# Four score banks late in row 0, and a second-layer tail with VectorE's last x1 and paired squares

## What was changed

From step 10 of row 0 on, the score tiles use four banks (0, 1, 2 and 5), all four tiles come ahead of the support product of the step before, and each waits for the product of its own tile. In the tail, the x1 of row 15 is worked out on VectorE in three parts with additions of held squares between them, and its two roots on GpSimd. All fifteen squares of column 14 are now in the tail: eight (even rows) are held squares with an addition of their own, ahead of x1; seven (odd rows) are accumulated in one bank with the square of column 15 of their row, with one addition for both.

```diff
@@ -25,9 +25,9 @@
 (ES, ESQ, ESK, ATT_BIAS, ATT_SCALE) = range(5)
 
 
+FOUR = 10
+
 FOLD_AT, SAVE_AT, RELEASE, TURN_AT, LIN_AT = 1, 2, 8, 9, 11
-
-HELD = 12
 
 GROUPS = [(i,) for i in range(NB)]
 
@@ -53,19 +53,28 @@
 
     beside = [[] for _ in range(STEPS + 1)]
     rest = []
-    for c in range(NB - 1):
+    for c in range(NB - 2):
         count = c + 1
         for i in range(count):
             s = NB * (c + 1) + RELEASE + (i * NB + NB - 1) // count
-            (beside[s] if s < STEPS and (c < NB - 2 or i < count - HELD) else rest).append((i, c))
-    return beside, rest + [(i, NB - 1) for i in range(NB)]
-
-
-BESIDE, TAIL = second_reads()
-
-AGAIN = [sq for some in BESIDE for sq in some] + TAIL
+            (beside[s] if s < STEPS else rest).append((i, c))
+    return beside, rest
+
+
+BESIDE, _REST = second_reads()
+
+
+HELD = [[sq] for sq in _REST] + [[(i, NB - 2)] for i in range(0, NB - 1, 2)]
+ROW_SUMS = [[(i, NB - 2), (i, NB - 1)] if i % 2 and i < NB - 1 else [(i, NB - 1)] for i in range(NB)]
+
+AGAIN = [sq for some in BESIDE for sq in some] + [sq for some in HELD + ROW_SUMS for sq in some]
 AGAIN_BEFORE = [sum(len(some) for some in BESIDE[:s]) for s in range(STEPS + 2)]
-FIRST_TAIL = len(AGAIN) - len(TAIL)
+FIRST_TAIL = AGAIN_BEFORE[STEPS + 1]
+
+SUMS = [[n] for n in range(FIRST_TAIL)]
+for _some in HELD + ROW_SUMS:
+    _n = SUMS[-1][-1] + 1
+    SUMS.append(list(range(_n, _n + len(_some))))
 
 LOADS = []
 for _s in range(STEPS):
@@ -74,8 +83,8 @@
 LOADS += [("again", n) for n in range(FIRST_TAIL, len(AGAIN))]
 PLACE = {use: n for n, use in enumerate(LOADS)}
 LAST_ADD = {}
-for _n, (_i, _c) in enumerate(AGAIN):
-    LAST_ADD[_i] = _n
+for _n, _some in enumerate(SUMS):
+    LAST_ADD[AGAIN[_some[0]][0]] = _n
 
 
 def two_layers(nc, adj_sq, x_nat, x_t, w_t, wqk_t, w1_rows, scalars, out):
@@ -121,7 +130,7 @@
             sup_t_ready fold_ready sup_saved nb_saved x1_ready ones_set first_zeroed
             xt_turned xt_ready self_added u_ready u_saved
             z_ready zz_ready r_part r_ready rn_ready y_ready ve_ready rstd_ready out_ready
-            out_stored tail_chain""".split()
+            last_norm last_norm_root last_spread last_spread_root out_stored tail_chain""".split()
         m = {n: sem(n) for n in names}
         scores_ready = [sem(f"scores_ready{t}") for t in range(T)]
         att_ready = [sem(f"att_ready{t}") for t in range(T)]
@@ -181,7 +190,9 @@
 
         def score_bank(s, t):
 
-            return sc[t % 2] if s < NB else sc[t]
+            if s < FOUR:
+                return sc[t % 2]
+            return sc[t] if s >= NB else bank[(0, 1, 2, 5)[t]]
 
 
         z_rows = h
@@ -283,8 +294,6 @@
                 for t in range(T):
                     if s >= 1:
                         pe.wait_ge(prod_ready[t], s)
-                    if s == NB and t < 2:
-                        pe.wait_ge(prod_ready[t + 2], s)
                     score(s, t)
 
             def score(s, t):
@@ -363,17 +372,18 @@
                 mm.then_inc(m["neigh_done"], 1)
 
             def again(n):
-                i, j = AGAIN[n]
-                at = PLACE["again", n]
-                pe.wait_ge(m["x1_ready"], j + 1)
-                pe.wait_ge(slot_landed[slot(at)], landed(at))
-                if n >= 1:
-                    pe.wait_ge(m["again_added"], added_before(n))
-                for t in range(T):
-                    o = D * (t % 2)
-                    mm = pe.matmul(again_acc(n)[o:o + D, :], with_one(j * T + t), ring[:, slot(at), t, :],
-                                   start=t < 2, stop=t >= 2)
-                mm.then_inc(m["again_done"], 1)
+                for at in SUMS[n]:
+                    i, j = AGAIN[at]
+                    place = PLACE["again", at]
+                    pe.wait_ge(m["x1_ready"], j + 1)
+                    pe.wait_ge(slot_landed[slot(place)], landed(place))
+                    if n >= 1 and at == SUMS[n][0]:
+                        pe.wait_ge(m["again_added"], added_before(n))
+                    for t in range(T):
+                        o = D * (t % 2)
+                        mm = pe.matmul(again_acc(n)[o:o + D, :], with_one(j * T + t), ring[:, slot(place), t, :],
+                                       start=at == SUMS[n][0] and t < 2, stop=at == SUMS[n][-1] and t >= 2)
+                    mm.then_inc(m["again_done"], 1)
 
             def fold_support(i):
                 pe.wait_ge(m["sup_t_ready"], i + 1)
@@ -436,13 +446,20 @@
                     pe.wait_ge(m["q2_ready"], 1)
                 for t in (0, 1):
                     if s >= 1:
-                        pe.wait_ge(prod_ready[t + 2], s)
+                        pe.wait_ge(prod_ready[t + 2 if s <= FOUR else t], s)
                     score(s, t)
-                if s >= 1:
+                if s >= 1 and s < FOUR:
                     support(s - 1)
                 for t in (2, 3):
-                    pe.wait_ge(prod_ready[t - 2], s + 1)
+                    if s < FOUR:
+                        pe.wait_ge(prod_ready[t - 2], s + 1)
+                    elif s == FOUR:
+                        pe.wait_ge(m["h_rows_ready"], NCH)
+                    else:
+                        pe.wait_ge(prod_ready[t], s)
                     score(s, t)
+                if s >= FOUR:
+                    support(s - 1)
                 if s + 2 < NB:
                     turn_qk(s + 2)
                 if s + 5 < NB:
@@ -470,7 +487,7 @@
             support(STEPS - 1)
             neighbours(STEPS - 1)
 
-            last = len(AGAIN) - NB
+            last = len(SUMS) - NB
             again(FIRST_TAIL)
             fold_support(NB - 1)
             for n in range(FIRST_TAIL + 1, last):
@@ -721,12 +738,12 @@
                 dve.tensor_tensor(qk32[j % 2][:, :, :, 0], tqk[j % 2], c2s, ALU.mult).then_inc(m["qk_ready"], 1)
 
             def add_again(n):
-                i = AGAIN[n][0]
+                i = AGAIN[SUMS[n][0]][0]
                 if n == 0:
                     dve.wait_ge(m["first_zeroed"], 1)
                 if i >= 1:
                     dve.wait_ge(m["nb_saved"], i)
-                dve.wait_ge(m["again_done"], n + 1)
+                dve.wait_ge(m["again_done"], SUMS[n][-1] + 1)
                 dve.tensor_tensor(nb_t[:, i, :], again_acc(n)[:, :], nb_t[:, i, :], ALU.add)\
                     .then_inc(m["again_added"], 1)
 
@@ -739,6 +756,38 @@
                     own = nb_t[o, i, :].rearrange("p (k b c) -> p k b c", b=2, c=P)[:, :, b, :]
                     ins = dve.tensor_tensor(own, own, x1_t[o, :, :], ALU.add)
                 ins.then_inc(m["self_added"], 1)
+
+            def last_norm():
+
+                dve.wait_ge(m["sup_saved"], NB)
+                dve.wait_ge(m["x1_ready"], NB - 1)
+                then(dve.tensor_tensor(wa[:, :, :], sup_n[:, :, :], sup_n[:, :, :], ALU.mult))
+                then(dve.tensor_reduce(rc[:, 6, :], wa[:, :, :], AX.X, ALU.add))
+                then(dve.scalar_tensor_tensor(out=rc[:, 5, :], in0=wa[:, :, 0], scalar=-2.0, in1=rc[:, 6, :],
+                                              op0=ALU.mult, op1=ALU.add))
+                then(dve.scalar_tensor_tensor(out=rc[:, 6, :], in0=rc[:, 5, :], scalar=-1.0, in1=rc[:, 5, :],
+                                              op0=ALU.mult, op1=ALU.max))
+                dve.tensor_scalar(rc[:, 6, :], rc[:, 6, :], 1e-8, None, ALU.max).then_inc(m["last_norm"], 1)
+
+            def last_spread():
+
+                dve.wait_ge(m["last_norm_root"], 1)
+                then(dve.tensor_tensor(wa[:, :, :], sup_n[:, :, :], spread(rc[:, 5, :]), ALU.mult))
+                dve.wait_ge(m["x_row_landed"], 16 * (NB - 2))
+                then(dve.tensor_tensor(wa[:, :, :], wa[:, :, :],
+                                       x_in[:, (NB - 1) % 2, :].rearrange("p (t d) -> p t d", d=D), ALU.add))
+                then(dve.tensor_reduce(rc[:, 0, :], wa[:, :, :], AX.X, ALU.add))
+                then(dve.tensor_scalar(rc[:, 1, :], rc[:, 0, :], 1.0 / D, None, ALU.mult))
+                then(dve.tensor_tensor(wc[:, :, :], wa[:, :, :], spread(rc[:, 1, :]), ALU.subtract))
+                then(dve.tensor_tensor(wb[:, :, :], wc[:, :, :], wc[:, :, :], ALU.mult))
+                then(dve.tensor_reduce(rc[:, 2, :], wb[:, :, :], AX.X, ALU.add))
+                dve.tensor_scalar(rc[:, 3, :], rc[:, 2, :], 1.0 / D, EPS, ALU.mult, ALU.add)\
+                    .then_inc(m["last_spread"], 1)
+
+            def last_x1():
+                dve.wait_ge(m["last_spread_root"], 1)
+                dve.tensor_tensor(x1_of(NB - 1), wc[:, :, :], spread(rc[:, 4, :]), ALU.mult)\
+                    .then_inc(m["x1_ready"], 1)
 
             def swap_queries(i):
                 o = slice(i * S, (i + 1) * S)
@@ -814,8 +863,15 @@
                     swap_queries(i + 2)
             for n in range(AGAIN_BEFORE[STEPS - 1], AGAIN_BEFORE[STEPS]):
                 add_again(n)
-            last = len(AGAIN) - NB
```

(16 more changed lines are left out.)

## The program it belongs to

```python
h = lorentz_linear(x, W, b, scale)
q = lorentz_linear(h, Wq, bq, scale_q)
k = lorentz_linear(h, Wk, bk, scale_k)
att = sigmoid((2 + 2 * (qm @ k.T)) / att_scale + att_bias)   # qm is q with its first column negated
support = (adj * att) @ h
inner = -support[:, :1] ** 2 + sum(support[:, 1:] ** 2)
x1 = layernorm(x + support / sqrt(max(abs(inner), 1e-8)))
deg = max(sum(adj, axis=1) + 1, 1)
z = concat([x1, (adj @ x1 + x1) / deg]) @ W1 + b1
out = relu(z)
x2 = layernorm(x1 + out / max(norm(out), 1e-12))
```

## The kernel as it stood

| what | value |
| --- | --- |
| median of 3 runs | 1485.7 us (1485.59 to 1489.83) |
| the profiled execution's own time | 1486.95 us |
| its span | 1485.1 us |
| TensorE busy | 1427.5 us (96%) |
| VectorE busy | 887.3 us (60%) |
| ScalarE busy | 844.2 us (57%) |
| GpSimd busy | 306.4 us (21%) |
| DMA | 419.21 MB, mean 282 GB/s |

### One profiled run, no edit

One profiled execution on the slowest core, in us unless ns is written; L12 is line 12 of the kernel. 1 busy time (PEld: TensorE's weight loads), 2 busy tenths in 40 slices (PEclk: granted clock), 3 DMA queues, 4 the chain that ended last, 5 costly groups with the idle time before them and its releaser, 6 DMA issues.

```text
span 1485.1 us, 24499 instructions
## 1 busy us (share of the span) xinstructions
PE 1427.5 (96%) x9376; PEld 712.7 (48%) x9376; DVE 887.3 (60%) x1640; ACT 844.2 (57%) x1538; POOL 306.4 (21%) x680
## 2 busy tenths in 40 slices
PE   7898999999999999999999999999999999999983
PEld 6553455555554545444444444444444444444431
DVE  5777777676665656565554646455555454545377
ACT  3767777766675656465554545454454453444267
POOL 4433303213030303030110303003020030030257
PEclk9989999999999999999999999999999999999997
DMA  9334779779786968686776878677777777877891
GB/s 317 151 114 171 251 300 330 276 273 337 263 345 232 362 255 352 253 335 262 320 286 267 336 288 347 239 299 317 287 315 280 288 316 282 312 298 297 318 378 42
DMA packets 61851, 419.21 MB, mean 282 GB/s; under 512 B 7074, under 2 KB 11363, under 8 KB 11493
## 3 DMA queue, kind: packets, MB, share of 16 engines
q1 hardware_dynamic: 61734, 417.64, 73.5%
HBM read 415.52 MB, written 2.10 MB: 281 GB/s over the span
## 4 chain that ended last, share of the span: by engine, by line
issue 77%; POOLq 14%; DVE 3%; POOL 3%; PE 1%; ACT 1%; DMA 0%; SPq 0%; DVEq 0%; ACTq 0%
POOLq L839 14%; POOL one_and_x L917 1%; DVE h L758 1%; POOLq L883 1%; POOL degree L904 1%; DVE neighbour_t L730 0%; POOL relu_sums L910 0%; DVE q_row_swapped L767 0%; DVE x_of_row L768 0%; DVE product L774 0%; DVE k_stack L766 0%; PE bank L311 0%; DMA w_folded<-wqk_t 0%; POOL row_scalars L865 0%; ACT k_stack L533 0%
## 5 line engine op out<-in xcount | busy, mean ns | idle before, releaser
L541 ACT ACTIVATE bank<-bank,score_constants 128x512 f32<-128x512 f32 x1024 | 707.4, 749 | 549.5 <-PE bank L298 548.9
L647 DVE TENSOR_TENSOR product<-bank,adjacency_ring 128x512 f32<-128x512 f32 x1024 | 663.9, 688 | 277.5 <-ACT bank L541 276.4
L349 PE MATMUL bank<-product,h 128*64 128x512 f32 x2048 | 491.2, 595 | 0.0
L295 PE MATMUL bank<-q_stack,k_stack 128*64 128x512 f16 x2048 | 421.7, 383 | 7.2 <-DVE product L647 7.2
L298 PE MATMUL bank<-q_row_swapped,k_stack 128*64 128x512 f16 x2048 | 421.2, 382 | 0.0
L730 DVE TENSOR_TENSOR neighbour_t<-bank,neighbour_t 128x512 f32<-128x512 f32 x136 | 93.9, 690 | 282.0 <-PE bank L374 282.0
L374 PE MATMUL bank<-adjacency_ring,one_and_x 128*64 128x512 f32 x1088 | 257.5, 592 | 0.0
L349 PEld LDWEIGHTS bank<-product,h 128*64 128x64 f32 x2048 | 171.5, 138 | 169.9 <-issue 138.3
L361 PE MATMUL bank<-adjacency_ring,one_and_x 128*64 128x512 f32 x960 | 229.2, 592 | 0.0
L861 POOL TENSOR_TENSOR work_a<-support_nat 128x256 f32<-128x256 f32 x16 | 9.8, 613 | 991.8 <-ACT support_nat L500 991.8
L295 PEld LDWEIGHTS bank<-q_stack,k_stack 128*64 128x64 f16 x2048 | 142.9, 110 | 132.7 <-issue 59.8
(11 more groups left out here) (115 smaller groups left out, 643.2 us busy)
## 6 DMA issues: line engine op xcount, KB each, us to landing
adjacency_ring<-adj_sq SPq DMA_DIRECT2D x392, 1024.0 KB, 6.9
x_of_row<-x_nat SPq DMA_DIRECT2D x16, 128.0 KB, 4.8
x<-product SPq DMA_DIRECT2D x16, 128.0 KB, 1.7
neighbour_t<-x_t SPq DMA_DIRECT2D x1, 1560.0 KB
neighbour_t<-x_t SPq DMA_DIRECT2D x2, 260.0 KB
w_rows_sb<-w_rows SPq DMA_DIRECT2D x1, 193.0 KB, 12.8
w_folded<-wqk_t SPq DMA_DIRECT2D x1, 32.5 KB
w_folded<-w_t SPq DMA_DIRECT2D x1, 16.2 KB
```

Of the source, the lines that this page charges most:

```text
L295: pe.matmul(to[o:o + D, :], kst[:, c + o:c + o + D], q1[:, i * S:(i + 1) * S], start=True, stop=False)
L349: mm = pe.matmul(acc_sup[o:o + D, :], h[:, j * T + t, :], prod[s % 2][:, t, :], start=k == 0 and t < 2, stop=k == NB - 1 and t >= 2)
L541: act.activation(of[:, :], of[:, :], ACT.Sigmoid, bias=cst[:, 6:7], scale=cst[:, 5:6]).then_inc(att_ready[t], 1)
L647: dve.tensor_tensor(prod[s % 2][:, t, :], score_bank(s, t)[:, :], ring[:, slot(n), t, :], ALU.mult)\
```

## On the chip

The edit saved 0.76% of the run time.

The changed kernel takes 1477.6 us (median of 9 runs, 1471.78 to 1480.50) beside 1485.7 us before (median of 9, 1484.19 to 1492.64). The ratio is 0.9924, 95% interval 0.9908 to 0.9939: 11.3 us faster, between 9.1 and 13.7. The profiled executions took 1476.38 us (span 1474.6) and 1486.95 us (span 1485.1).

A forecast was written before the change was run, and what follows sets the result against it. TensorE was taken as busy nearly without a gap between the two places, VectorE as setting the tail's row phase. Row 0's 4 us and the tail's 9.2 us gave 1485.7 - 13.2 = 1472.5 us, range 1467.5 to 1479.

The forecast's parts named there:

- 4 from row 0: Row 0, steps 10 to 15: four score banks save 4 us, about 3 us of it in steps 14 and 15.
- 9.2 from the tail: Tail: row phase 12.0 us earlier, less 0.8 us for a bank wait and 2 us for a slower start.
- treated x1 as a condition: Tail: x1 on VectorE, about 9 us, fits inside the 12 us of the seven squares left after the fold.
- the pairing as hiding on TensorE: Row phase: VectorE sets 3.55 us a row; TensorE needs 3.0 us with paired squares, so those nearly hide.
- The row phase was to start 12.0 us earlier: Tail: three squares leave row 15 (5.2 us), and eight squares, not twelve, stand ahead of x1 (6.9 us).
- a wait on a bank whose addition comes late: Tail, held squares: a loss of 0.8 us taken off the row phase's earlier start.
- The chain of x1: Tail, VectorE: some sixteen short operations, two roots and a few additions between them, about 9 us.
- the slower start of the rows: Start of the row phase: one more square before the first linear layer and longer spacing of first rows, 2 us lost.
- Steps 14 and 15: Row 0: with four banks these steps come near 3.5 us instead of 5.04 and save about 3 us.
- Steps 10 and 11: Row 0: these steps are full on VectorE and ScalarE and save little.

## Review

### Why the prediction held, and where it was off

The forecast was 1472.5 us (1467.5 to 1479), 13.2 us less: 4 from row 0 and 9.2 from the tail. Measured: 1477.6 us, 11.3 us less by the ratio (9.1 to 13.7), 8.1 us less by the two medians.

**Main cause.** The larger part of the gain is TensorE work moved to where VectorE sets the pace. At the end of the kernel come sixteen rows, and from the fourth to the last but one each takes 3.55 us of VectorE without a gap. Before the change TensorE was busy in only 24.0 of 40 us there (from the fourth row's scaling on, VectorE in 38.07); after it TensorE is busy in 30.6 of 40 us, VectorE in 38.07 as before, and the rows keep their pace. What moved in are seven squares of 1.72 us, which had stood ahead of these rows or in row 15. The turning of x1 (its transposes on TensorE, with which the last column starts) comes 11.75 us earlier: 5.15 by three squares that left row 15, 6.60 by the shorter run of held squares, those that are multiplied while x1 is made. 3.3 us are given back in the first rows, where TensorE still sets the pace: 8.4 us in all. With only the tail changed, and row 0 on two banks as before, the kernel was 7.9 us faster than before (ratio 0.9947, 0.9927 to 0.9966).

**Two parts that only work together, and a third that adds to them.** With x1 on VectorE but the squares as before the ratio was 0.9975 (0.9956 to 0.9994), no better than the four banks by themselves (0.9967), and the tail was 92.6 us, beside 92.3 before the change: x1 lay ready for 11 us. With the squares moved but x1 on GpSimd the ratio was 0.9964, again that of the four banks alone and 5.9 us slower than the full change: TensorE waited 5.70 us for x1. With the squares moved and x1 on VectorE, but each square added by itself, the tail was 4.1 us longer than in the full change: of seven more additions five fall where VectorE sets the pace, at 0.84 us each with a wait that this kernel needs between two of them. The times of that kernel (ratio 0.9948, 0.9925 to 0.9971) overlap those of the full change, so this part rests on the traces. The prediction treated x1 as a condition and not as a gain, and took the pairing as hiding on TensorE; both are what these runs show. It did not price the saved additions apart; the one addition for two squares is half of the tail's gain.

**The tail's terms.** The row phase was to start 12.0 us earlier, less 0.8 us for a wait on a bank whose addition comes late. It came 11.75 us earlier: the wait was about 0.2 us, since TensorE's seven held squares from the second on took 12.3 us, beside 12.0 for seven times 1.72. The chain of x1 was estimated at 9 us and took 7.3, additions between included. The term that was put too low is the slower start of the rows: 2 us were expected, and 3.3 came. The first row's scaling follows the turning by 8.44 us in place of 6.72 (one more square in front of it), and from the first row's scaling to the last's it is 52.68 us in place of 51.15, since the first rows now come at TensorE's uneven pace (3.90 and 2.18 us apart, before 2.19 and 2.18). Net 8.4 us instead of 9.2.

**GpSimd against VectorE.** The same x1 took 17.2 us on GpSimd (1395.66 to 1412.82 us in the trace before) and 7.3 us on VectorE, which left the two roots on GpSimd. One reason is in the rows: a sum over 64 features is one reduction of 0.42 us on VectorE, and on GpSimd six halvings of 2.2 us in all; an elementwise operation on 256 columns takes 0.43 us on VectorE and 0.61 on GpSimd. The Trainium skill, GPSIMD Engine Reference, section 4.1 Engine selection, has it so: reductions along the free dimension and elementwise work on tiles belong on VectorE. This case's trace agrees; and it adds that the move pays only when something waits for the result.

**Row 0.** 4 us were expected, and the kernel with four banks alone was 4.9 us faster (ratio 0.9967, 0.9950 to 0.9984). Steps 14 and 15 fell from 5.04 us to 3.47 and 3.45 us, TensorE's own time, as forecast. Step 13 fell from 5.12 to 4.25 us. Steps 10 and 11, where little was expected, took 6.5 and 5.1 us in the run with four banks alone and 6.7 and 6.1 us before, about 1.1 us less by their starts. The transposes of q and k that end these steps stayed 6.51 us apart, so this is where a step's first tile comes, and the time is gained behind step 12: from its transposes to step 16 it was 16.6 us before and 11.7 us with four banks. Step 12 hardly moved (6.65 us before, a spell at the lower clock in it, to 6.51): TensorE waits 2.21 us there for the transposes' input, which GpSimd finishes 0.11 us before they start, and not for a bank. The four banks came together with another order, the support product behind all four score tiles, and no run separates the two. The Trainium skill, Perfetto Trace Analysis, section Matmul Optimizations, advises to leave none of the eight banks unused; the trace agrees for steps 13 to 15, and shows in step 12 that banks don't help where another chain sets the step.

**The point and the median.** The forecast lies 5.1 us below the measured median. 1.9 of these are the gain (13.2 beside 11.3 us by the ratio); the other 3.2 lie between ratio and medians. The sum of terms was subtracted from a median as if all executions began alike. They don't. Of the nine executions three took 1471.78 to 1471.99 us and six 1476.38 to 1480.50 us. In seven traces, whose code up to step 10 is the same, step 10 began at 116.95 to 124.41 us. The prediction had no term for this; its range did hold the median, 1.4 us from its upper end, with some luck. In the profiled execution after, step 10 began at 120.36 us, and a spell at the lower clock stretched steps 10 to 15 to 30.8 us, beside 29.3 in the kernel with four banks alone, where step 10 began at 116.95 us. Without these two, 1476.38 - 3.4 - 1.5 = 1471.5 us, where the fastest three lie. That those three had such a start is argued and not shown: none of them was traced.

### What to carry to other kernels

In the tail of a kernel ask which engine sets each stretch, and move the other engine's work into it: here TensorE had 16 us to spare in 40, beside VectorE's rows. Work moved in must not add to the engine that sets the pace, so sum in the accumulator and evacuate once; and whatever had been hidden by the moved work (here x1) must be shortened as far as its cover shrinks, or the wait comes back in full. A chain made faster without taking away its cover gives nothing.

### What the runs showed of the hardware

**A wait on TensorE can cost more than its length.** With x1 on GpSimd, TensorE stood idle for 5.70 us; the granted clock then was 0.50 for about 5 us, a 512-column square took 3.4 us instead of 1.72, and the tail grew by 8.3 us where the wait explains 5.7. A shorter wait did so in some executions only: the five kernels with four banks all wait 2.21 us in step 12 of row 0, and the score matmuls behind it show the lower level in two of the traces (0.64 us for a pair) and the upper in three (0.41 us).

**The clock's rise early in the kernel comes at different times.** From the first matmuls to about 46 us both executions show the durations of the lower level (1.2 GHz): at 40 us 0.64 us for a pair of score matmuls in place of 0.38. TensorE's timeline where one of them has left it, before:

```profile
46.11 0.60 PE L318 MATMUL bank<-ident,h 128*128 128x128 f32 x4
46.55 1.90 PE L311 MATMUL bank<-w_folded,neighbour_t 65*128 65x64 f32 x16
48.38 0.41 PE L295 MATMUL bank<-q_stack,k_stack 128*64 128x512 f16 x2
```

and after:

```profile
46.05 1.06 PE L327 MATMUL bank<-ident,h 128*128 128x128 f32 x4
46.90 3.52 PE L320 MATMUL bank<-w_folded,neighbour_t 65*128 65x64 f32 x16
50.35 0.64 PE L304 MATMUL bank<-q_stack,k_stack 128*64 128x512 f16 x2
```

The same instructions take 1.90 us in one and 3.52 us in the other. The first product for the support starts at 49.27 us before and at 52.06 us after, and step 10 begins 1.9 us later. The column PEclk showed 1.00 in both stretches of this trace, so here the lower clock is read from the durations. The Trainium skill, TensorE: Matmul & The Clock Gate, section What's actually happening, says that the number of slow matmuls at a start differs from run to run of the same kernel; the traces agree. A change in such a kernel is judged by the ratio over many runs: in seven traces with the same code up to there step 10 began up to 7.5 us apart, for reasons that no edit touches. How much of this is the clock's rise is not shown.
